# Two heads' first keys inverted on GpSimd and VectorE, and one group applied in two parts, in an eight-core transformer kernel

**Profile.** One profiled execution on the slowest core, in us unless ns is written; L12 is line 12 of the kernel. 1 busy time (PEld: TensorE's weight loads), 2 busy tenths in 40 slices (PEclk: granted clock), 3 DMA queues, 4 the chain that ended last, 5 costly groups with the idle time before them and its releaser, 6 DMA issues.

```text
span 88.8 us, 1703 instructions; the slowest of 8 cores (88.1 to 88.8 us)
## 1 busy us (share of the span) xinstructions
PE 77.8 (88%) x613; PEld 62.5 (70%) x613; DVE 61.5 (69%) x185; ACT 53.9 (61%) x91; POOL 42.4 (48%) x53
## 2 busy tenths in 40 slices
PE   4999999998898879993899879799999999999900
PEld 3778897477656547783665437499999999999900
DVE  2464684878766999995994684678676357376670
ACT  5346476777574999999999982663333313333710
POOL 6500304050099989999809950057599970000000
PEclk9999999999999955599999999999999999999999
DMA  1999999999610000000000000000000000000002
GB/s 40 156 241 278 273 361 296 341 355 352 264 44 4 0 0 7 0 0 0 0 0 0 7 0 0 0 0 4 0 7 0 0 4 0 0 0 7 0 0 59
DMA packets 2247, 6.89 MB, mean 78 GB/s; under 512 B 381, under 2 KB 1021, under 8 KB 2110
## 3 DMA queue, kind: packets, MB, share of 16 engines
q1 hardware_dynamic: 2094, 6.71, 25.1%
q10 hardware_dynamic: 144, 0.07, 0.3%
HBM read 6.65 MB, written 0.13 MB: 76 GB/s over the span
## 4 chain that ended last, share of the span: by engine, by line
PE 55%; ACT 26%; DVE 12%; issue 3%; DVEq 0%
PE bank L1095 11%; PE bank L803 9%; ACT sb_w L468 8%; ACT sb_w L485 7%; PE bank L1047 6%; PE bank L1049 6%; PE bank L1048 6%; ACT sb_w L490 5%; PE bank L806 2%; DVE sb_stats L530 2%; DVE sb_z L610 1%; ACT L493 1%; PE bank L943 1%; ACT sb_slots L460 1%; PE bank L825 1%
## 5 line engine op out<-in xcount | busy, mean ns | idle before, releaser
L803 PE MATMUL bank<-sb_idle_high 128*128 128x256 bf16 x137 | 21.1, 306 | 3.4 <-ACT sb_w L485 1.8
L803 PEld LDWEIGHTS bank<-sb_idle_high 128*128 128x128 bf16 x137 | 14.8, 111 | 7.5 <-ACT sb_w L485 2.3
L519 ACT ACTIVATE sb_silu<-bank 128x256 f32<-128x256 f32 x22 | 8.4, 384 | 16.3 <-PE bank L1049 15.9
L371 POOL TENSOR_TENSOR sb_gu_low<-sb_gu_raw,sb_gu_high 128x512 fp32r<-128x512 f32 x11 | 14.1, 1278 | 0.8
L1047 PE MATMUL bank<-sb_x_high,sb_gu_high 128*128 128x256 f32 x42 | 13.4, 319 | 0.0
L1095 PE MATMUL bank<-sb_down_raw,sb_h 128*128 128x128 f32 (+1 forms) x88 | 13.2, 275 | 0.0
L777 DVE TENSOR_TENSOR sb_h<-bank,sb_silu 128x256 f32<-128x256 f32 (+2 forms) x23 | 9.3, 407 | 5.4 <-ACT sb_silu L519 5.3
L1049 PE MATMUL bank<-sb_x_high,sb_gu_low 128*128 128x256 f32 x42 | 11.9, 282 | 0.0
L1048 PE MATMUL bank<-sb_x_low,sb_gu_high 128*128 128x256 f32 x42 | 11.8, 282 | 0.0
L1095 PEld LDWEIGHTS bank<-sb_down_raw,sb_h 128*128 128x128 f32 (+1 forms) x88 | 11.7, 191 | 0.0
L1047 PEld LDWEIGHTS bank<-sb_x_high,sb_gu_high 128*128 128x128 f32 x42 | 8.0, 190 | 0.0
(11 more groups left out here) (216 smaller groups left out, 151.7 us busy)
## 6 DMA issues: line engine op xcount, KB each, us to landing
sb_gu_raw<-w_gu SPq DMA_DIRECT2D x3, 768.0 KB, 12.2
sb_down_raw<-w_down SPq DMA_DIRECT2D x1, 1536.0 KB, 18.3
sb_w_exp<-w_exp SPq DMA_DIRECT2D x1, 512.0 KB, 7.1
sb_gu_raw<-w_gu SPq DMA_DIRECT2D x1, 512.0 KB, 15.1
sb_front<-front SPq DMA_DIRECT2D x1, 384.0 KB, 8.9
sb_rows<-rows SPq DMA_DIRECT2D x1, 264.0 KB, 4.4
sb_sel_norms_raw<-sel_norms SPq DMA_DIRECT2D x1, 260.0 KB
sb_sel_lanes_raw<-sel_lanes SPq DMA_DIRECT2D x1, 256.0 KB, 7.9
```

The lines of the kernel that those rows point to most:

```text
L371: pool.tensor_tensor(gu_low[:, lanes], gu_raw[:, lanes], gu_high[:, lanes].bitcast(F32), ALU.subtract).then_inc(s["w_low"], 1)
L519: nc.scalar.activation(silu[u % RING][:], gu_banks[u % 4][:, 0:SEQ], ACT.Silu).then_inc(s["silu"], 1)
L803: mm(bank[at][:, 0:SEQ], idle_high[:, 0:P], idle_high[:], start=True, stop=True)
```

**Starting point.**

- median of 3 runs (lowest, highest): 90.67 us (90.65, 92.94)
- time of the profiled execution: 90.65 us
- its span, slowest core (all cores): 88.8 us (88.1 to 88.8)
- busy: PE, DVE, ACT, POOL: 77.8, 61.5, 53.9, 42.4 us
- chain that ended last: PE, ACT, DVE: 55%, 26%, 12%
- `remainders` on GpSimd: L371, L369: 1278 ns, 610 ns each

**Computes.**

```python
sq = q2 + swapaxes(k2, -1, -2) - 2.0 * einsum('bhqd,bhkd->bhqk', Q, K)
dist = sqrt(maximum(sq, 0.0))
W = (SHEP_EPS + dist) ** (-2)
W = W / (SHEP_EPS + sum(W, axis=-1, keepdims=True))
A = einsum('bhqk,bhkd->bhqd', W, V)
O = (G * A)                      # 16 heads back to [t, 128]
x = layernorm(x + x + O @ W_out.T + b_out)
```

**Patch.** Heads 14 and 15, first 128 keys (`third`), leave ScalarE's third run. GpSimd adds eps, squares and multiplies the two heads; VectorE takes the reciprocal; GpSimd multiplies both by it. GpSimd also takes over from VectorE the last product of heads 0 and 1. Group 0 is applied in two parts, heads 2 and 3 behind group 1 and heads 0 and 1 behind group 2, and the order of the groups becomes 1, 2, 0, 3. The products with `xb1` go ahead of group 1, and group 0 is turned back behind both halves of the last group. GpSimd rounds piece 3 once all groups are divided, and pieces 4 and 5 with the later ones. The PSUM banks are dealt out anew to match. A list of semaphore names is left out of the diff.

```diff
--- before.py
+++ after.py
@@ -199,14 +199,16 @@
         qk_banks, norms_bank, vg_bank = bank[0:2], bank[2], bank[0]
         d_pairs = [psum[:, i:i + 2, :] for i in (0, 4, 2, 6)]
         first_slots, slot_banks = (bank[4], bank[5]), {1: bank[6], 2: bank[7], 3: bank[3]}
-        avT_banks, av_banks, last_banks = bank[2:5], (bank[3], bank[1], bank[7], bank[4]), (bank[5], bank[2])
+        avT_banks, av_banks, last_banks = bank[2:5], (bank[4], bank[1], bank[7], bank[2]), (bank[5], bank[3])
         oT_banks, out_banks, x3T_banks = (bank[1], bank[3]), (bank[6], bank[0]), bank[1:3]
         gu_banks, down_banks = bank[0:4], bank[4:8]
         r3 = [b[:, 0:D] for b in out_banks]
 
         HIGHS_ACT = (0,)
 
-        ORDER = (1, 0, 2, 3)
+        ORDER = (1, 2, 0, 3)
+
+        third = w[:, HEADS - 2:HEADS, 0:SEQ]
 
         def slots_of(g, side):
 
@@ -357,6 +359,19 @@
                 pool.wait_ge(s["inverse"], 1)
                 pool.tensor_tensor(w[:, 2:4, :], w[:, 2:4, :], product[:, 1, :].unsqueeze(1).to_broadcast([P, 2, TILES * SEQ]), ALU.mult
                                    ).then_inc(s["w_pool"], 1)
+                pool.wait_ge(s["dist"], PAIRS + 1)
+                pool.tensor_tensor(third, third, eps[:].unsqueeze(2).to_broadcast([P, 2, SEQ]), ALU.add).then_inc(s["w_pool"], 1)
+                pool.wait_ge(s["w_pool"], 8)
+                pool.tensor_tensor(third, third, third, ALU.mult).then_inc(s["w_pool"], 1)
+                pool.wait_ge(s["w_pool"], 9)
+                pool.tensor_tensor(product[:, 1, 0:SEQ], w[:, HEADS - 2, 0:SEQ], w[:, HEADS - 1, 0:SEQ], ALU.mult
+                                   ).then_inc(s["w_pool"], 1)
+                pool.wait_ge(s["inverse"], 2)
+                pool.tensor_tensor(w[:, 0:2, :], w[:, 0:2, :], product[:, 0, :].unsqueeze(1).to_broadcast([P, 2, TILES * SEQ]), ALU.mult
+                                   ).then_inc(s["w_pool"], 1)
+                pool.wait_ge(s["inverse"], 3)
+                pool.tensor_tensor(third, third, product[:, 1, 0:SEQ].unsqueeze(1).to_broadcast([P, 2, SEQ]), ALU.mult
+                                   ).then_inc(s["w_pool"], 1)
 
 
             def remainders(piece):
@@ -374,13 +389,12 @@
             for piece in range(3):
                 remainders(piece)
             first_heads()
-            pool.wait_ge(s["w_dve"], 1)
-            for piece in range(3, 6):
-                remainders(piece)
+            pool.wait_ge(s["o"], GROUPS)
+            remainders(3)
             pool.wait_ge(s["shifted1"], 1)
             pool.tensor_tensor(route[1]["exps"][:], euler[:], route[1]["shifted"][:], ALU.pow).then_inc(s["exp1"], 1)
             pool.wait_ge(s["cw"], 1)
-            for piece in range(6, PIECES):
+            for piece in range(4, PIECES):
                 remainders(piece)
 
         @block.scalar
@@ -477,10 +491,10 @@
                 nc.scalar.activation(w[:, HEADS - 2 + i, :], w[:, HEADS - 2 + i, :], ACT.Sqrt).then_inc(s["dist"], 1)
 
 
-            runs = (w[:, 4:8, :], w[:, 8:12, :], w[:, 12:16, 0:SEQ], w[:, 12:16, SEQ:2 * SEQ])
+            runs = (w[:, 4:8, :], w[:, 8:12, :], w[:, 12:14, 0:SEQ], w[:, 12:16, SEQ:2 * SEQ])
 
             def logs(i):
-                act.wait_ge(s["dist"], (4, 6, 9, 9)[i])
+                act.wait_ge(s["dist"], (4, 6, 7, 9)[i])
                 part = runs[i]
                 nc.scalar.activation(part, part, ACT.Ln, bias=eps[:, 0:1]).then_inc(s["logd"], 1)
 
@@ -695,10 +709,9 @@
             values_and_gates()
             dve.wait_ge(s["w_pool"], 6)
             nc.vector.reciprocal(product[:, 0, :], product[:, 0, :]).then_inc(s["inverse"], 1)
-            dve.wait_ge(s["inverse"], 2)
-            nc.vector.tensor_tensor(w[:, 0:2, :], w[:, 0:2, :], product[:, 0, :].unsqueeze(1).to_broadcast([P, 2, TILES * SEQ]), ALU.mult
-                                    ).then_inc(s["w_dve"], 1)
             gather(0)
+            dve.wait_ge(s["w_pool"], 10)
+            nc.vector.reciprocal(product[:, 1, 0:SEQ], product[:, 1, 0:SEQ]).then_inc(s["inverse"], 1)
 
 
             def divide(n):
@@ -968,21 +981,22 @@
                 last = mm(vg_bank[:, t * 2 * D:(t + 1) * 2 * D], x2T[:, t, :], w_vg, start=True, stop=True)
             last.then_inc(s["vg_p"], 1)
 
-            def apply(g):
+            def apply(g, heads=range(PER_GROUP)):
                 for kt in range(TILES):
-                    for i in range(PER_GROUP):
+                    for i in heads:
                         head = g * PER_GROUP + i
                         weights = w[:, head if g else head ^ 1, kt * SEQ:(kt + 1) * SEQ]
                         last = mm(avT_banks[g][i * SLOT:(i + 1) * SLOT, 0:SEQ], values[:, kt, head, :], weights,
                                   start=kt == 0, stop=kt == TILES - 1, tile_position=(0, i * SLOT))
-                last.then_inc(s["avT_p"], 1)
+                return last
 
             def apply_last(kt, t):
 
                 for i in range(PER_GROUP):
                     head = (GROUPS - 1) * PER_GROUP + i
+                    inverted = kt == 0 and head >= HEADS - 2
                     at = kt * SEQ + t * P
-                    last = mm(last_banks[t][i * SLOT:(i + 1) * SLOT, 0:P], values[:, kt, head, :], w[:, head, at:at + P],
+                    last = mm(last_banks[t][i * SLOT:(i + 1) * SLOT, 0:P], values[:, kt, head, :], w[:, head ^ 1 if inverted else head, at:at + P],
                               start=kt == 0, stop=kt == TILES - 1, tile_position=(0, i * SLOT))
                 return last
 
@@ -1004,28 +1018,29 @@
                 keep_busy(BUSY[9 + i], 1)
             pe.wait_ge(s["values"], 1)
             pe.wait_ge(s["gates"], 1)
+            pe.wait_ge(s["xb1"], 1)
+            for t in range(TILES):
+                mm(r3[t], ident, xb1[:, t, :], start=True, stop=False)
             pe.wait_ge(s["w"], 1)
-            apply(1)
-            pe.wait_ge(s["xb1"], 1)
-            for t in range(TILES):
-                mm(r3[t], ident, xb1[:, t, :], start=True, stop=False)
+            apply(1).then_inc(s["avT_p"], 1)
             pe.wait_ge(s["w_pool"], 7)
-            pe.wait_ge(s["w_dve"], 1)
-            apply(0)
+            apply(0, (2, 3))
             turn_back(0)
             pe.wait_ge(s["w"], 2)
-            apply(2)
+            apply(2).then_inc(s["avT_p"], 1)
+            pe.wait_ge(s["w_pool"], 11)
+            apply(0, (0, 1)).then_inc(s["avT_p"], 1)
             turn_back(1)
+            pe.wait_ge(s["w_pool"], 12)
             pe.wait_ge(s["w"], 3)
-            pe.wait_ge(s["avT"], 2)
             for t in range(TILES):
                 apply_last(0, t)
-            turn_back(2)
             for t in range(TILES):
                 pe.wait_ge(s["w"], 4 + t)
                 apply_last(1, t).then_inc(s["avT_p"], 1)
+            turn_back(2)
             turn_back(3)
-            keep_busy(BUSY[3], 2)
+            keep_busy(BUSY[3], 5)
             pe.wait_ge(s["o"], GROUPS)
             for t in range(TILES):
                 turn(oT_banks[t], o, t).then_inc(s["oT_p"], 1)
```

More of the change, by code:

```diff
@@ L109, in build @@
             lanes_low norms_p norms_high norms slots_p vg_p values gates slots_act slots_dve d_p u u_act dist logd
-            w inverse w_pool w_dve avT_p avT avT_act av_p rden1 o0 o oT_p oT oT_act out_p xb0 xb1 stats4 std4 rstd4 offset4 x3 x3_act
+            w inverse w_pool avT_p avT avT_act av_p rden1 o0 o oT_p oT oT_act out_p xb0 xb1 stats4 std4 rstd4 offset4 x3 x3_act
             x3T_p x_high x_low x3T x3T_act logits1_p logits1 chain1 shifted1 exp1 picked1 cw w_high_act w_high_pool w_low
@@ L1006, in _ @@
             pe.wait_ge(s["gates"], 1)
-            pe.wait_ge(s["w"], 1)
-            apply(1)
             pe.wait_ge(s["xb1"], 1)
@@ L1011, in _ @@
                 mm(r3[t], ident, xb1[:, t, :], start=True, stop=False)
+            pe.wait_ge(s["w"], 1)
+            apply(1).then_inc(s["avT_p"], 1)
             pe.wait_ge(s["w_pool"], 7)
-            pe.wait_ge(s["w_dve"], 1)
-            apply(0)
+            apply(0, (2, 3))
             turn_back(0)
             pe.wait_ge(s["w"], 2)
-            apply(2)
+            apply(2).then_inc(s["avT_p"], 1)
+            pe.wait_ge(s["w_pool"], 11)
+            apply(0, (0, 1)).then_inc(s["avT_p"], 1)
             turn_back(1)
+            pe.wait_ge(s["w_pool"], 12)
             pe.wait_ge(s["w"], 3)
-            pe.wait_ge(s["avT"], 2)
             for t in range(TILES):
                 apply_last(0, t)
-            turn_back(2)
             for t in range(TILES):
```

**Predicted.** Bound by a relay ending in the last group of heads (ScalarE, TensorE, VectorE); GpSimd's later start less the transposes leaves about 0.2 us, back-to-back divisions make it 0.5 us later: 91.2 us, range 90.4 to 91.8.

**After the run.** The kernel now needs 0.52% more time.

The changed kernel takes 91.06 us (median of 11 runs, lowest 90.82) against 90.65 us before in the same session; the ratio is 1.0052, 95% interval 1.0038 to 1.0066. It is slower by half a per cent, as forecast in direction and nearly in size (91.2 us, so +0.53 us; measured +0.41 by the medians and 0.47 by the ratio). Some runs of every kernel, here 2 of the 11 changed and 4 of the 11 before, are slower with a lower granted clock on some cores, and all ratios leave them out. The profiled execution took 90.82 us, its slowest core's span is 89.0 us.

What follows compares the result with a forecast made beforehand.

Steps and rivals of the forecast that it cites:

- GpSimd replaces ScalarE as the limit: Start of the last group: ScalarE's part ready near 49.0 us instead of 49.9, but GpSimd's queue now sets the start.
- GpSimd needs about 6.4 us for its five added operations: GpSimd's queue from 44.12: add 0.95, square 0.95, product 0.6, heads 0 and 1 2.36, last product 1.2; 6.1 plus gaps.
- the allowance for gaps, 0.3: GpSimd's queue: idle time between the added operations, taking their sum from 6.1 us to some 6.4.
- The last group starts when GpSimd's last product is done, at 50.5: TensorE may begin the last group at about 50.5 us, once GpSimd is done, instead of 49.94.
- The transposes behind the last application give back 0.37: TensorE's two transposes, 0.37 us, stand behind the last application instead of inside it, leaving about 0.2 us of delay.
- Two sets of divisions in a row bring the loss to 0.5 us: VectorE divides group 0 directly ahead of the last group, 0.73 us each from about 52.2, ending near 53.65, 0.5 later.
- The expert weights rounded later are still in time: GpSimd's later rounding should not delay the experts: piece 4 is needed about a microsecond after GpSimd has it.
- The strongest way to the other side, 90.2 us,: GpSimd's half-size operations shorter than by columns, divisions overlap, ScalarE's 0.9 us partly comes through: 90.2 us; no chance given.

**Why the prediction was right, and where it was not.**

The main cause: in the changed kernel the last group of heads waits for GpSimd's queue. GpSimd adds eps to, squares and multiplies heads 14 and 15 (2.9 us) and only then makes the product of heads 0 and 1 (2.37 us) that VectorE made before; TensorE applies heads 0 and 1 behind that, and the last group behind them. With this one product left out the kernel took 1.0002 times the time before (0.9982 to 1.0023), against 1.0052 with it, and the first expert unit started 0.48 us sooner, as far behind the start of GpSimd's product of heads 2 and 3 as in the kernel before (16.01 us; times up to 16.01 below are counted from that start on the same core, times from 50 on from the start of the span). Putting the product back on VectorE did not help: it took 1.0081 times the time before, because VectorE and GpSimd then waited for each other (1.23 became 2.10 us, 0.73 became 1.59) and GpSimd's last product ended at 9.28 instead of 8.86 us.

- *GpSimd replaces ScalarE as the limit.* Right. GpSimd's share of the chain went from nothing to 20%, ScalarE's from 26% to 5%, and ScalarE stood idle for 1.67 us behind its last Exp. Its relief of 0.86 us (its last Exp ends at 8.32 instead of 9.18) is spent there. It would not have come through without the taken-over product either: with that left out the last group still started 0.36 us later than before (8.55 against 8.19 us), as the inversion of heads 14 and 15 itself ended at 8.50.
- *GpSimd needs about 6.4 us for its five added operations.* Right: 6.49 us. By columns alone four of them were taken a little short (1.04 for 0.95, 0.73 for 0.6, 1.29 for 1.2), and the allowance for gaps, 0.3, made up for it.
- *The last group starts when GpSimd's last product is done, at 50.5.* This step failed. GpSimd was done at 50.43, but TensorE was still at the second part of group 0 and two transposes until 50.61. The prediction had no term for that part. Two heads take 1.06 us and four take 1.07: with all four heads applied at the late place the kernel took the same time (1.0051 against 1.0052). Counted on the same core, the last group starts 0.85 us later than before, where the prediction had 0.56; 0.18 of the difference is this stretch of TensorE's, the rest GpSimd's queue, which ended about 0.1 us later than forecast.
- *The transposes behind the last application give back 0.37.* Right in kind, too small: the last group's application took 1.08 us instead of 1.59, so 0.51.
- *Two sets of divisions in a row bring the loss to 0.5 us.* The size was too large, 0.3 us put down for it and 0.15 measured. The three misses (0.29 too little, 0.14 and 0.15 too much) cancel, so it is luck that the sum, +0.49 us measured in the trace and 0.5 forecast, fits better than its terms.
- *The expert weights rounded later are still in time.* Right: 31.0 us from the first expert unit to the end before and after, and GpSimd had piece 4 at 65.44, 1.0 us before TensorE began the first unit that needs it; about a microsecond was forecast. But the prediction saw in the later rounding only a risk. With the rounding put back to its early place the changed kernel took 1.0151 times the time before, 0.9 us more, because VectorE's multiplications of two SBUF tensors, 0.22 us each, wait for the GpSimd operation that runs (0.84 and 1.11 us recorded). The divisions now come later and would meet the rounding. With the rounding early the kernel took about 92.0 us by its ratio, above the forecast's range of 90.4 to 91.8: the forecast was kept inside it partly by luck, through a part of the change in which it had seen only a risk.
- *The strongest way to the other side, 90.2 us,* did not come: no half-size operation of GpSimd was shorter than by columns.

The waiting of the two engines for each other is what the Trainium skill's page "SBUF — State Buffer" describes in its section "Who interferes with whom": a VectorE instruction with two SBUF inputs contends with a GpSimd instruction that reads SBUF, and the one that issues first has the shared ports for its whole length. By that rule, the traces agree: 0.22 us becomes 0.84 beside a subtraction and 0.70 beside a cast, and a division that reads a PSUM bank stays at 0.22. Where both came within 0.02 us of each other, VectorE's multiplication got in on one core of eight, and there it took 0.23 us and the cast behind it 0.68 instead of 0.61; which of two so close ones goes first could not be read from the recorded starts.

**What to carry to other kernels.**

Before work is moved to GpSimd, write down its queue behind the point and ask who waits for the last entry; relief of the engine that was the limit is worth only the distance to the next one. Here there was none: GpSimd's new path ended at 8.50 us even without the taken-over product, and the last group had started at 8.19 before. Put no VectorE operation with two SBUF inputs that is on the path beside GpSimd work: a filler such as the rounding is free only until it meets one, and moving it out of the way was worth more here (0.86 us) than the rest of the change cost (about 0.5). Four heads' products side by side on strips of the array took no less time when two of them were taken out (1.06 against 1.07 us), so a split buys an early start and pays the full time twice.

**What the runs showed of the hardware.**

A wait of VectorE or GpSimd for the other does not appear as idle time but inside the recorded duration of the one that waits: 1.23 became 2.10 us, 0.73 became 1.59, 0.22 became up to 1.11. Over all eight kernels and their 64 cores, each of the 145 multiplications by the gates that began while a GpSimd operation ran ended at least 0.07 us behind the end of that operation. The changed kernel has one of them itself (0.73 to 0.77 us beside GpSimd's last product), off the path. The sign to look for is a group of equal operations with one long member that ends just behind an operation of the other engine.

The four heads' products, each 32 rows of output, on their own strips: 16 matmul records in 1.07 us, 8 records of two heads in 1.06 us. The Trainium skill's page "TensorE: Matmul & The Clock Gate", section "Why this matters for your kernels", says that matmuls with few output rows (small M) run at the same time when each is put on its own column group of the array; the traces agree: the four starts of a set lie mostly within 0.02 us, and four heads take as long as two.

GpSimd's recorded times fit a fixed part and a slope: add and square 1.89 us for 1024 columns and 1.04 for 512, so 1.66 ns a column and 0.19 us; products of two tensors 2.37, 1.28 and 0.73 us for 1024, 512 and 256 columns, so 2.1 ns a column and again 0.2 us.
